# Layer-norm statistics, residual add and coefficients moved off VectorE in a top-k attention; the tower's final norm spread over three engines

### What does this kernel compute?

```python
h = tower(x)                  # ends in layernorm(h, norm_w, norm_b)
h = concatenate([broadcast(cls_tok), h], axis=1)              # (64, 198, 128)
h = h + attn(_layernorm(h))
h = h + ffn(_layernorm(h))

def attn(x):                                   # 8 heads of width 16
    alpha = einsum('bhnd,bhsd->bhns', Q, K) * dh ** 0.25
    mag = abs(alpha)                           # the phase cancels in babs
    probs = babs / (babs.sum(-1, keepdims=True) + 1e-08)
    tp, ti = top_k(probs, k)                   # k = 198 // 10 = 19
    tp = tp / (tp.sum(-1, keepdims=True) + 1e-08)
    out = einsum('bhnk,bhnkd->bhnd', tp, V[ti])
    return out @ Wo.T
```

### What does the change do?

In the norm, ScalarE normalises, GpSimd computes reciprocal deviation and shift and multiplies by the weight row, VectorE measures and adds the bias row; all small tiles, `z` and a new `y` have two buffers, and the loop is written out.

```diff
+            for it in range(NG + 2):
+                if it < NG:
+                    statistics(it)
+                    aggregate(it)
+                if it >= 2:
+                    add_shift(it - 2)
...
+            def deviations(it):
+                k = it % 2
+                pool.wait_ge(mv_done, it + 1)
+                if it >= 2:
+                    pool.wait_ge(z_done, it - 1)
+                P.tensor_scalar(rstd[:, k], mv[:, k, :, :, 1], EPS, None, ALU.add).then_inc(veps_done, 1)
+                P.tensor_scalar(nmean[:, k], mv[:, k, :, :, 0], -1.0, None, ALU.mult).then_inc(nmean_done, 1)
...
+                P.tensor_tensor(rstd[:, k], rstd[:, k], neghalf[:], ALU.pow).then_inc(rstd_done, 1)
...
+                P.tensor_tensor(shift[:, k], nmean[:, k], rstd[:, k], ALU.mult).then_inc(shift_done, 1)
+            def scale(it):
+                pool.wait_ge(z_done, it + 1)
+                if it >= 2:
+                    pool.wait_ge(added, it - 1)
+                P.tensor_tensor(rows(y[:, it % 2]), rows(z[:, it % 2]), row(0), ALU.mult).then_inc(scaled, 1)
...
+            for it in range(NG + 1):
+                if it < NG:
+                    deviations(it)
+                if it >= 1:
+                    scale(it - 1)
```

```diff
+            def add_squares(n, img):
+                upto(act, nmean_done, n, 1)
+                upto(act, veps_done, n, 0)
+                act.sem_inc(spare, 1)
+                for c in range(2):
+                    last = nc.scalar.activation(junk[:, 2 + c], h[:, img, c, :], ACT.Square, bias=nmean[:, c:c + 1],
+                                                accum_out=squares[:, c:c + 1])
+                last.then_inc(squares_done.sem, 1)
...
                     normalise(n + 2, (n + 2) % B)
+                    add_rows(n + 3, (n + 3) % B)
                     front(n + 2, par)
+                    add_squares(n + 3, (n + 3) % B)
                     upto(act, kept, n, 1)
                     act.sem_inc(spare, 1)
                     magnitudes(n + 2, par)
                     back(n)
                     values(n + 2, par)
+                    copy_proj(n)
...
-                measure(n + 2, next_img)
-                V.tensor_scalar(small[:, 1, :], total[:, par, :], 1e-8, 1e-8, ALU.add, ALU.mult).then_inc(coef_done.sem, 1)
-                statistics(n + 2)
-                V.tensor_tensor(small[:, 2, :], small[:, 0, :], small[:, 1, :], ALU.add).then_inc(coef_done.sem, 1)
-                V.reciprocal(small[:, 3, :], small[:, 2, :]).then_inc(coef_done.sem, 1)
-                    upto(dve, proj_ready, n, 1)
-                    V.tensor_tensor(hp, hp, PR[:, 0:2 * DIM], ALU.add).then_inc(added.sem, 1)
...
+            def means(n):      
+                upto(pool, sums_done, n, 1)
+                upto(pool, z_done, n, 0)
+                pool.sem_inc(spare, 1)
+                nc.gpsimd.tensor_scalar(nmean[:], sums[:], -1.0 / DIM, None, ALU.mult).then_inc(nmean_done.sem, 1)
...
+                    means(n + 3)
                     deviations(n + 3)
+                    coefficients(n + 1, 1 - par)
                     upto(pool, wT_ready, n, AU)
                     weigh(n + 1, 1 - par)
+                    add_back(n)
```

More of the change, by code:

```diff
@@ L742, in build_norm @@
 def build_norm(nc, B, normw_in, cls_in, h):
+    NG = B // G
     with ExitStack() as ctx:
@@ L747, in build_norm @@
         wb = sb("norm_wb", [C, 2, DIM])
-        stats = sb("n_stats", [C, G, 2, 6])
-        mv = sb("n_mv", [C, G, 2, 2])
-        rstd = sb("n_rstd", [C, G, 2])
+        stats = sb("n_stats", [C, 2, G, 2, 6])
+        mv = sb("n_mv", [C, 2, G, 2, 2])
+        rstd = sb("n_rstd", [C, 2, G, 2])
+        nmean = sb("n_nmean", [C, 2, G, 2])
+        shift = sb("n_shift", [C, 2, G, 2])
         neghalf = sb("n_neghalf", [C, G, 2])
         z = sb("n_z", [C, 2, G, 2, DIM])
[L753 to L761, removed]
+        y = sb("n_y", [C, 2, G, 2, DIM])
+        loaded, filled, cls_stored = sem("norm_loaded"), sem("n_filled"), sem("cls_stored")
+        stats_done, mv_done, veps_done, nmean_done, rstd_done, shift_done, z_done, scaled, added = (
+            sem(f"n_{x}") for x in ("stats_done", "mv_done", "veps_done", "nmean_done", "rstd_done", "shift_done",
+                                    "z_done", "scaled", "added"))
+        rows = lambda t: t.rearrange("p j c d -> p (j c) d")
+        row = lambda n: wb[:, n:n + 1, :].to_broadcast([C, 2 * G, DIM])
         block = ctx.enter_context(nc.Block())
@@ L766, in _ @@
             sp.dma_start(wb[:], normw_in).then_inc(loaded, 16)
-            sp.wait_ge(shifted.sem, shifted.after(B // G, 0))
+            sp.wait_ge(added, NG)
             sp.dma_start(h[C - 1:C, :, 1, :], cls_in).then_inc(cls_stored, 16)
@@ L772, in _, with statistics @@
         def _(dve):
-            def statistics(it, img):
+            def statistics(it):
+                if it >= 2:
+                    dve.wait_ge(mv_done, it - 1)
                 for j in range(G):
                     for c in range(2):
-                        nc.vector.bn_stats(stats[:, j, c, :], h[:, img + j, c, :]).then_inc(stats_done.sem, 1)
-                dve.wait_ge(stats_done.sem, stats_done.after(it, 2 * G))
-                dve.sem_inc(spare, 1)
+                        nc.vector.bn_stats(stats[:, it % 2, j, c, :], h[:, it * G + j, c, :]).then_inc(stats_done, 1)
@@ L779, in statistics, with aggregate @@
+            def aggregate(it):
+                dve.wait_ge(stats_done, 2 * G * (it + 1))
+                if it >= 2:
+                    dve.wait_ge(shift_done, it - 1)
                 for j in range(G):
                     for c in range(2):
-                        agg = nc.vector.bn_aggr(mv[:, j, c, :], stats[:, j, c, :])
-                agg.then_inc(mv_done.sem, 1)
-            dve.wait_ge(loaded, 16)
-            statistics(0, 0)
-            with dve.Fori(0, B // G) as it:
-                dve.wait_ge(rstd_done.sem, rstd_done.after(it, 1))
+                        agg = nc.vector.bn_aggr(mv[:, it % 2, j, c, :], stats[:, it % 2, j, c, :])
+                agg.then_inc(mv_done, 1)
@@ new lines, in add_shift, with _ @@
+            def add_shift(it):
+                dve.wait_ge(scaled, it + 1)
+                nc.vector.tensor_tensor(rows(h[:, it * G:it * G + G]), rows(y[:, it % 2]), row(1), ALU.add).then_inc(added, 1)
+            dve.wait_ge(loaded, 16)
+            for it in range(NG + 2):
[4 more added lines that the diff above has]
+                    add_shift(it - 2)
+        @block.gpsimd
+        def _(pool):
+            P = nc.gpsimd
+            def deviations(it):
+                k = it % 2
+                pool.wait_ge(mv_done, it + 1)
+                if it >= 2:
+                    pool.wait_ge(z_done, it - 1)
+                P.tensor_scalar(rstd[:, k], mv[:, k, :, :, 1], EPS, None, ALU.add).then_inc(veps_done, 1)
+                P.tensor_scalar(nmean[:, k], mv[:, k, :, :, 0], -1.0, None, ALU.mult).then_inc(nmean_done, 1)
+                pool.wait_ge(veps_done, it + 1)
+                P.tensor_tensor(rstd[:, k], rstd[:, k], neghalf[:], ALU.pow).then_inc(rstd_done, 1)
+                pool.wait_ge(nmean_done, it + 1)
+                pool.wait_ge(rstd_done, it + 1)
+                P.tensor_tensor(shift[:, k], nmean[:, k], rstd[:, k], ALU.mult).then_inc(shift_done, 1)
+            def scale(it):
+                pool.wait_ge(z_done, it + 1)
+                if it >= 2:
+                    pool.wait_ge(added, it - 1)
+                P.tensor_tensor(rows(y[:, it % 2]), rows(z[:, it % 2]), row(0), ALU.mult).then_inc(scaled, 1)
+            P.memset(neghalf[:], -0.5).then_inc(filled, 1)
+            pool.wait_ge(filled, 1)
+            pool.wait_ge(loaded, 16)
+            for it in range(NG + 1):
[3 more added lines that the diff above has]
+                    scale(it - 1)
@@ L788, in _ @@
+        @block.scalar
+        def _(act):
+            for it in range(NG):
+                act.wait_ge(shift_done, it + 1)
+                if it >= 2:
+                    act.wait_ge(scaled, it - 1)
                 for j in range(G):
                     for c in range(2):
-                        zz = nc.vector.tensor_scalar(z[:, 0, j, c, :], h[:, it * G + j, c, :], mv[:, j, c, 0:1],
-                                                     rstd[:, j, c:c + 1], ALU.subtract, ALU.mult)
-                zz.then_inc(z_done.sem, 1)
@@ L794, in _ @@
[L794 to L814, removed]
+                        zz = nc.scalar.activation(z[:, it % 2, j, c, :], h[:, it * G + j, c, :], ACT.Identity,
+                                                  scale=rstd[:, it % 2, j, c:c + 1], bias=shift[:, it % 2, j, c:c + 1])
@@ L817 @@
+                zz.then_inc(z_done, 1)
 AQ, AK, AV, AO = 0, 128, 256, 384
@@ L837, in build_attention @@
         wts = sb("a_wts", [128, ANW])
-        stats = sb("a_stats", [C, 2, 6])
-        mv = sb("a_mv", [C, 2, 2])
+        junk = sb("a_junk", [C, 4, DIM])
```

(100 more changed lines are left out.)

### What does the profiler show before the change?

One profiled execution on the slowest core, in us unless ns is written; L12 is line 12 of the kernel. 1 busy time (PEld: TensorE's weight loads), 2 busy tenths in 40 slices (PEclk: granted clock), 3 DMA queues, 4 the chain that ended last, 5 costly groups with the idle time before them and its releaser, 6 DMA issues. The chain is left out here.

```text
span 7421.0 us, 210763 instructions
## 1 busy us (share of the span) xinstructions
PE 6325.6 (85%) x81086; PEld 4855.7 (65%) x81086; DVE 6462.9 (87%) x23467; ACT 3445.1 (46%) x7573; POOL 2207.5 (30%) x3167
## 2 busy tenths in 40 slices
PE   8899999999999992677777777689898989898988
PEld 7676676667666661455555555477777777777777
DVE  2788888888888886899999999699999999999998
ACT  1577676767677771455555555222222222222222
POOL 0344444444444443344444444101010101101010
PEclk9999999999999996788888888799998999999998
DMA  6222222222222220000000000100000000000000
GB/s 221 68 62 62 68 59 67 56 72 56 68 58 65 60 63 1 5 5 5 4 4 5 4 4 5 36 11 9 11 9 11 9 11 9 11 9 11 9 11 7
DMA packets 294704, 245.51 MB, mean 33 GB/s; under 512 B 36150, under 2 KB 284249, under 8 KB 293372
## 3 DMA queue, kind: packets, MB, share of 16 engines
q1 hardware_dynamic: 293756, 232.82, 11.4%
HBM read 61.50 MB, written 13.04 MB: 10 GB/s over the span
## 5 line engine op out<-in xcount | busy, mean ns | idle before, releaser
L624 DVE TENSOR_REDUCE negmax<-S 99x4 f32<-99x788 f32 x1024 | 997.7, 974 | 282.1 <-PE S L376 274.9
L499 ACT ACTIVATE probs<-ST 99x792 f32<-99x792 f32 x1024 | 848.1, 828 | 484.5 <-PE ST L386 479.3
L1452 PE MATMUL f_IN<-f_zT,f_wd 128*128 128x256 f32 x3200 | 827.0, 406 | 0.0
L1464 PE MATMUL f_AA<-f_hotp,f_hot 64*128 64x32 bf16 x38400 | 550.0, 175 | 278.5 <-DVE f_act L1726 232.1
L1464 PEld LDWEIGHTS f_AA<-f_hotp,f_hot 64*128 64x128 bf16 x38400 | 513.2, 94 | 380.9 <-issue 363.9
L1477 PEld LDWEIGHTS f_OT<-f_wu,f_act 128*128 128x128 f32 x6400 | 731.7, 192 | 6.0 <-issue 0.9
L1477 PE MATMUL f_OT<-f_wu,f_act 128*128 128x128 f32 x6400 | 732.2, 275 | 0.8 <-issue 0.8
L1452 PEld LDWEIGHTS f_IN<-f_zT,f_wd 128*128 128x128 f32 x3200 | 596.1, 198 | 146.7 <-issue 50.6
L1529 ACT ACTIVATE f_act<-f_IN 128x512 f32<-128x512 f32 x800 | 477.9, 597 | 430.0 <-PE f_IN L1452 430.0
L938 PE MATMUL a_SC<-a_kT,a_qm 128*128 128x198 f32 (+1 forms) x1716 | 499.6, 456 | 198.3 <-ACT a_kT L1016 174.2
L376 PE MATMUL S<-ks,qs 96*99 96x198 bf16 x4096 | 539.8, 254 | 107.8 <-DVE negmax L624 96.1
(11 more groups left out here) (191 smaller groups left out, 13021.4 us busy)
## 6 DMA issues: line engine op xcount, KB each, us to landing
qs<-parts SPq DMA_DIRECT2D x768, 99.0 KB, 2.2
ks<-parts SPq DMA_DIRECT2D x768, 99.0 KB, 2.3
xbuf<-x_in SPq DMA_DIRECT2D x64, 588.0 KB, 4.7
f_hx<-tokens SPq DMA_DIRECT2D x50, 128.0 KB, 3.2
f_hr<-tokens SPq DMA_DIRECT2D x50, 128.0 KB, 3.2
out<-f_hr SPq DMA_DIRECT2D x50, 128.0 KB, 1.8
qs<-mrows SPq DMA_DIRECT2D x256, 9.3 KB
tokens<-h SPq DMA_DIRECT2D x64, 49.5 KB
```

What stands on the lines that cost most here:

```text
L499: A.activation(probs[:, p].rearrange("p h k w -> p h (k w)"), ST[:, :, 0:2 * W], ACT.Exp, scale=float(HD) ** -0.5).then_inc(st_taken, 1)
L624: V.tensor_reduce(negmax[:, j, :, 2 * p:2 * p + 2].rearrange("p q h -> p h q"), S[:, :, 0:2 * W].rearrange("p h (q k) -> p h q k", q=2)[:, ...
L1452: mm = nc.tensor.matmul(IN[k % 2][:, m * STEP:m * STEP + STEP], wd[:, 2 * k + m, :], zT[:, par, :], start=True, stop=True)
L1464: mm = nc.tensor.matmul(AA[slot][c][:, t * NP:t * NP + NP], hot[64 * c:64 * c + 64, g % 2, tt // TL, :, tt % TL], hotp[64 * c:64 * c + 64, ...
```

### How long did it take before?

| | |
|---|---|
| median of three runs | 7421.98 us |
| profiled execution, its own time / span of its records | 7422.8 / 7421.0 us |
| busy over the span: PE, DVE, ACT, POOL | 85%, 87%, 46%, 30% |
| final norm: first statistics to last add of the norm | 2848.0 to 2987.6 us |
| attention, 3020 to 4500 us: busy PE, DVE, ACT, POOL | 1141.60, 1455.08, 767.65, 667.48 of 1480.00 us |
| granted TensorE clock in that stretch | 0.85 |

### What happened to the run time?

The kernel now needs 0.83% more time.

The changed kernel takes 7482.77 us (median of 7482.07 to 7486.61) against 7422.93 us before: a ratio of 1.0083, with a 95% interval of 1.0069 to 1.0096. It is 60 us slower. Two stages moved in opposite directions.

The account below looks back on a forecast made before the run. GpSimd was to bound the norm, and a loop from GpSimd's subtract to the last transpose the attention, at 25.65 us per image. Sum: 7422 - 42 + 4 + 19 + 4 = 7407 us, stated as 7406; range 7370 to 7450 us.

Parts of the forecast that it names:

- The loop: Attention: GpSimd's subtract, scaling, residual, mean, then squares, magnitudes, transposes; 25.65 us per image, 19 us lost in all.
- the 12.3 us from the subtract to the first magnitude: Attention: subtract and scale 10.2 us, residual, mean and hand-overs 1.2, two squares 0.9.
- the 13.0 us from the first magnitude to the last transpose: Attention: stretch read from the trace before the change, 3524.40 to 3537.40 us, and counted for every image.
- its way to the other side: Attention: hand-overs and accumulator reads lengthen an image to 26.3 us, losing 61 us, 7449 us in all; slower had 0.23.
- VectorE's relief: Attention: the change takes about 1.7 us per image from VectorE, which alone would give 106 us.
- The norm: Final norm: GpSimd bounds at 5.9 us per group, from 8.53; sixteen groups gain 42 us, about 4 lost in filling.
- the multiply by the weight row: Final norm: GpSimd's 1024-wide multiply, about 1.8 us per group, scaled from 4.48 us for 2574 elements.
- the held-up step, the small steps and the hand-overs: Final norm, per group: 1.2 us of GpSimd being held up, about 1.2 for three small steps and hand-overs.
- VectorE holds up GpSimd: Final norm: GpSimd's power, 1.67 us alone, took 2.59 beside VectorE's wide tensor_tensor; one remaining VectorE add costs 1.2 us.

### Why was the prediction wrong?

The prediction was 7406 us, slightly faster, with a range of 7370 to 7450 us; measured were 7482.8 us, 0.83% slower.

**The main cause of the loss** is a new loop through GpSimd, in which TensorE's half clock counts in full. ScalarE's squares for image n+3 stand ahead of the magnitudes of image n+2, and need a mean that GpSimd computes behind its whole weighting of image n and a residual add. So the first magnitude came 12.2 us after the start of GpSimd's subtract instead of 5.8 us. The subtract of the next image then waited for TensorE's last transpose (514 us of waiting in 1400 us) and no longer for VectorE. With GpSimd's order alone altered, the mean ahead of the 4.48 us scaling and all added work in place, the kernel took 7368.5 us: 114 us less. Inside the loop, an image with the clock at full from its first magnitude on took 25.4 us, hardly more than the 25.35 us of before; most images took 27.1 to 27.3 us, with the scores at half the clock.

**The loop was foreseen; its length was the failed step.** The prediction put it at 25.65 us per image, 19 us lost in all; it took 26.90 us, 99 us more than before in 64 images. Of its terms, the 12.3 us from the subtract to the first magnitude were right (12.19 us in the trace). The term mis-sized was the 13.0 us from the first magnitude to the last transpose. It was read from one image, scored at full clock from its first magnitude on. In the loop most images were scored at a granted clock of 0.50, and the term was up to 6.65 + 8.2 = 14.85 us; only one image in eight came to 25.4 us, below the forecast's 25.65 us. On average 1.25 us were missing per image, 80 us in 64 images, and the forecast was off by 77 us. The prediction did name a longer loop (26.3 us) as its way to the other side, but from hand-overs and accumulator reads, and these were as sized. The trace of before had the price of the clock: from the first magnitude to the first transpose its next image took 6.42 us where the one read took 4.80 us, the least of 21 in a row (5.6 us on average). There VectorE hid the difference; in the loop it counted in full. With idle matmuls, whose results nobody uses, the clock rose from 0.82 to 0.96, and with the loop left in place the kernel took 7435.8 us, 47 us less. The Trainium skill ("TensorE: Matmul & The Clock Gate", section "HAM oscillation — how this bites in real kernels") tells of a loop in which TensorE waits for a DMA in every round and starts each round again at the half clock. The trace shows the like with a wait for ScalarE's keys: 0.50 from 3517 to 3527 us after a wait of 2.70 us, and 1.00 from 3528 us.

**That VectorE's relief would give 106 us by itself** was wrong as well. With the loop opened, an image took 25.14 us, only 0.2 us less than before: there the chain of ScalarE and TensorE was nearly as long as VectorE's search had been. Only with the loop open and the clock raised to 1.00 by idle matmuls did VectorE bound again, at 24.0 us per image and 7297.5 us in all. That is 1.3 us per image and some 84 us in 64, not 1.7 us and 106 us. The gain sat behind two limits, of which the prediction saw one.

**The norm came out as forecast, in part by luck.** It was forecast at 5.9 us per group of four images, with GpSimd as the bound, and at 38 us of gain; the trace shows 5.79 us on average (the last group came sooner than the others) and 41 us, and with the norm changed alone the kernel took 7376.3 us against 7423.0 us. GpSimd does bound: in the steady groups, 5.95 us apart, its steps follow each other without a wait. But the multiply by the weight row took 2.35 us where 1.8 were counted, and the held-up step, the small steps and the hand-overs 1.9 us where 2.4 were counted, and the two misses cancelled. That VectorE holds up GpSimd was right: next to VectorE's add its first step took 1.28 us, and 0.24 us in the first group, where no such add ran.

```profile
2851.19 0.24 POOL L811 TENSOR_SCALAR n_rstd<-n_mv 99x8 f32<-99x8 f32 x1 [4.45 <-DVE n_mv L787]
...
2862.99 2.35 POOL L823 TENSOR_TENSOR n_y<-n_z,norm_wb 99x1024 f32<-99x1024 f32 x1
...
2865.37 1.23 DVE L792 TENSOR_TENSOR h<-n_y,norm_wb 99x1024 f32<-99x1024 f32 x1 [2.50 <-POOL n_y L823]
2865.43 1.28 POOL L811 TENSOR_SCALAR n_rstd<-n_mv 99x8 f32<-99x8 f32 x1
```

These lines are the timeline of the changed norm. The Trainium skill ("SBUF — State Buffer", section "SBUF: two separate sides") says that a VectorE operation with two SBUF inputs and a GpSimd operation that reads SBUF exclude each other for a whole instruction. These rows agree with it: GpSimd's step ends at 2866.71 us, just behind VectorE's add at 2866.60 us.

### What carries over to other kernels?

When work moves to another engine, write down where it stands in that engine's order and what stands ahead of what it waits for; a tiny result behind a long instruction can close a loop over four engines. When a chain that had slack becomes the bound, size it by its spread over many images and by the granted clock, not by one image. Before counting on the relief of a saturated engine, look for the next longest chain at the clock it really gets.

### What did the runs show of the hardware?

TensorE came out of its wait for the keys, 2.4 to 2.7 us, at half the clock in each of twelve images in a row of the changed kernel (2.98 us for the first eight score instructions, 1.61 us for eight at full clock). The images differed in how long the low level lasted: the granted clock was 0.51 from 3462.4 to 3469.2 us in an image of 25.4 us, and 0.50 from 3489.7 to 3499.9 us in the next one, of 27.1 us. The pattern came back every eight images (25.4 us once, 26.2 once, 27.1 to 27.3 six times), which is one turn of the kernel's loop; what decides how long the low level lasts stays open. Idle matmuls worth about 2.3 us of TensorE per image at full clock (0.82 + 1.50), put into the waits, raised the granted clock of the attention from 0.85 to 1.00 once the loop was open, and the time fell by 71 us, from 7368.5 to 7297.5 us. GpSimd's power took 2.42 us for 13 elements in each of 128 partitions, and 0.71 us for two in each of 99.
